# Layer 0 experts, the work done there for later layers: int16 rounding of the keys, no clip of the values, block-format limits on bfloat16 values

## The chip, the cores and the metric

The kernel runs on the 8 cores of one Trainium2 chip. Each core computes four of the 32 sequences (256 rows of 256 numbers) through all layers and works without the other cores. The metric is the time of the slowest core, in device microseconds. A core has five engines that run their own instruction queues side by side and wait for each other by semaphores: PE (TensorE, matrix products), DVE (VectorE), ACT (ScalarE), POOL (GpSimd) and SP (SyncE, which issues the transfers).

## The reference, cut to what matters

Four layers, each an attention over a context and a feed-forward part. The stage that matters here is the feed-forward part of layer 0, a mixture of experts. During it the kernel also prepares three things that depend on weights and context alone: the keys and values of layer 2's attention, and the weights of the feed-forward parts of layers 1, 2 and 3.

```python
# layer 0 experts (all experts are computed, the unused ones weighted 0)
h = silu(x @ wg_e) * (x @ wu_e);  acc = acc + h @ wd_e * w_e[:, None]

# layer 2 attention: fake quantisation of keys (per head) and values (per column)
s = maximum(max(abs(x), axis) / 127.0, 1e-08)
q = clip(round(x / s), -127.0, 127.0) * s
k = _fq_sym(k, axis=-1);  v = _fq_sym(v, axis=2)

# layer 3 feed-forward: block format of the weights, blocks of 32
sexp = floor(log2(amax of the block)) - 2
q = clip(round(x / scale_of_element) * scale_of_element, -6.0, 6.0) * exp2(sexp)
```

## The kernel before

A stage `l0f` computes the experts in 47 **blocks** of 128 hidden columns (the last has 96), numbered 0 to 46 by `b`. For each block PE makes gate and up products (L1122) and a product that spreads the experts' weights (L1126), ACT applies Silu to the gate (L1153), DVE multiplies twice (L1165 into `l0f_half`, L1168 into `l0f_hid`), and PE adds the down product two blocks later (L1134). PSUM has two buffers (`DEPTH = 2`): PE may begin the products of block b only once DVE has made `l0f_hid` of block b - 2. SP loads the weights of two blocks at a time into a ring of four places; it begins a load when PE has finished with the place.

The class `Ahead` puts the work for later layers between the blocks. After a block's own instructions each engine issues what a table gives for this `b`; the tables are written out by hand:

```python
ROUND_VALUES_AT = (0, 11)
KEYS_AT = ((1, 2, 3, 4, 5), (6, 7, 8, 9, 10), (9, 12, 13, 14, 15), (15, 17, 18, 19, 20), (21, 22, 23, 24, 25), (26, 27, 28, 29, 30), (30, 32, 33, 34, 35), (35, 37, 38, 39, 40))
MX_AT = ((0, 4, 5, 6, 7, 8), (8, 10, 12, 13, 14, 15), (17, 18, 19, 20, 21, 22), (23, 25, 26, 27, 28, 29), (31, 32, 33, 34, 36, 37), (37, 39, 40, 41, 42, 43))
```

- **Keys**, eight units: the first number is the block in which PE projects (L697), the other four are those in which DVE runs the parts of `round_keys`: read and scale, round, split in bfloat16 pieces (two parts). `Steps` makes each instruction wait for the one before it.
- **Values**, two rows: DVE takes maxima (L859), ACT scales and shifts (L775), DVE clips (L867, five blocks after the first), ACT writes them (L781).
- **Block-format weights** ("mx"), six units of 1024 columns: DVE runs the six parts of `round_mx`, the last of which writes `l0f_mx`. Before it DVE waits until the transposes of the unit before it have read `l0f_mx` (`mx_turned`).

SP's queue is in order. After the load for a finished pair of blocks it runs `Ahead.sync`: at b = 12 it waits until two mx units are made (`mx_made` 2, which is the end of DVE's block 15) and then loads the next layer-3 weights (L634); only then come the next expert weights. At b = 32 it loads the last layer-2 weights (L638), whose magnitudes ACT sums from block 36 on (L822). Transposes of finished keys, values and mx units are issued by SP too (`turn`, L719 to L731), ahead of the expert weights of that pair.

## Time and profile before

| | us |
|---|---|
| median of 3 runs | 660.66 (659.59 to 668.08) |
| profiled execution, whole | 663.06 |
| its span, slowest core (core 7) | 661.3 |
| spans of the 8 cores | 650.1 to 661.3 |
| stage of the 47 blocks on core 7 | 183.65 to 349.34 |

The profiled execution is one run: 663.06 is its time, 661.3 the stretch from the first to the last instruction of its slowest core. All times of instructions below are from core 7 and count from the span's start. A row of the timeline gives start and duration; a row of windows gives, for a stretch, how long each engine was busy in it, the granted clock of TensorE and the share of the DMA engines.

### The profile page before, as it was taken

To read this page: it belongs to the slowest core of one execution; us is meant where nothing else is said; L and a number is where in the kernel's file an instruction comes from. 1 tells how busy PE (TensorE), PEld (TensorE's weight loads), DVE (VectorE), ACT (ScalarE), POOL (GpSimd) and SP (SyncE) were. 2 spreads that over 40 slices of the span, in tenths; PEclk is the share of its full clock that TensorE was granted. 3 is DMA by queue.
4 is the path that set the end of the run, shared out by engine and by line. 5 is a ranking of instruction groups with operands and counts; after the bars stand their busy time and mean duration, and the time that the engine had idled before them with its cause. 6 is when DMAs were issued, how large, how long until landed. Compare 5 with 4: busy or idle time off the path is not lost. (4 is left out here: it accounts for less than half of the span.)

```text
span 661.3 us, 9386 instructions; the slowest of 8 cores (650.1 to 661.3 us)
## 1 busy us (share of the span) xinstructions
PE 518.1 (78%) x2984; PEld 361.9 (55%) x2984; DVE 469.1 (71%) x1188; ACT 359.0 (54%) x833; POOL 54.8 (8%) x96
## 2 busy tenths in 40 slices
PE   0899999997999887999986768677887634596643
PEld 0688888875478765887874466322222221264511
DVE  4577777775479999899875635588888828348365
ACT  6577777772374266534633434688989824123221
POOL 1122222220100000000002251000000000000000
PEclk9999999997999999999998969955555557687856
DMA  8502222450726949977931081089899932000000
GB/s 240 191 1 97 96 97 96 146 158 0 230 76 177 250 100 246 227 170 188 272 68 32 1 275 49 1 168 171 152 161 162 150 75 55 0 1 1 0 1 16
DMA packets 130657, 76.04 MB, mean 115 GB/s; under 512 B 100560, under 2 KB 126256, under 8 KB 129456
## 3 DMA queue, kind: packets, MB, share of 16 engines
q1 hardware_dynamic: 130608, 75.44, 47.4%
q8 instruction: 24, 0.39, 0.2%
q14 instruction: 25, 0.20, 0.1%
HBM read 51.57 MB, written 0.26 MB: 78 GB/s over the span
## 5 line engine op out<-in xcount | busy, mean ns | idle before, releaser
L2119 ACT ACTIVATE l2x_r<-l2x_ps_s,l2x_shift,l2x_q_scale 128x512 int16<-128x512 f32 (+1 forms) x96 | 87.2, 914 | 15.8 <-DVE l2x_shift L2150 14.5
L2134 DVE TENSOR_REDUCE l2x_top<-l2x_ps_s 128x1 f32<-128x512 f32 (+1 forms) x96 | 79.7, 863 | 14.2 <-PE l2x_ps_s L2086 13.9
L2086 PE MATMUL l2x_ps_s<-KT,l2x_QT 64*128 64x512 bf16 x128 | 66.9, 600 | 24.0 <-ACT l2x_r L2119 21.7
L1122 PE MATMUL l0f_ps_g<-HT,l0f_up 128*128 128x256 f32 (+1 forms) x188 | 49.7, 387 | 14.8 <-DVE l0f_hid L1168 9.8
L319 PE MATMUL l0x_ps<-l0x_w_buf,l0x_xs 128*128 128x256 f32 (+1 forms) x256 | 51.9, 347 | 8.7 <-ACT l0x_xs L448 6.5
L1153 ACT ACTIVATE l0f_half<-l0f_ps_g 128x256 f32<-128x256 f32 (+1 forms) x47 | 17.9, 380 | 64.4 <-PE l0f_ps_g L1122 64.4
L319 PEld LDWEIGHTS l0x_ps<-l0x_w_buf,l0x_xs 128*128 128x128 f32 x256 | 41.9, 202 | 15.2 <-issue 5.7
L1122 PE MATMUL l0f_ps_u<-HT,l0f_up 128*128 128x256 f32 (+1 forms) x188 | 49.0, 384 | 0.0
L1134 PE MATMUL l0f_ps_y<-l0f_down,l0f_hid 128*128 128x256 f32 (+1 forms) x188 | 48.1, 379 | 0.0
L1122 PEld LDWEIGHTS l0f_ps_g<-HT,l0f_up 128*128 128x128 f32 (+1 forms) x188 | 34.0, 189 | 25.0 <-issue 8.2
L386 ACT ACTIVATE l0x_normal<-l0x_ps,l0x_shift,l0x_rstd 128x128 f32<-128x128 f32 x96 | 37.0, 455 | 10.4 <-DVE l0x_shift L471 10.4
L2086 PEld LDWEIGHTS l2x_ps_s<-KT,l2x_QT 64*128 64x128 bf16 x128 | 10.3, 104 | 57.6 <-ACT l2x_r L2119 54.1
L1122 PEld LDWEIGHTS l0f_ps_u<-HT,l0f_up 128*128 128x128 f32 (+1 forms) x188 | 35.9, 191 | 5.1
L1134 PEld LDWEIGHTS l0f_ps_y<-l0f_down,l0f_hid 128*128 128x128 f32 (+1 forms) x188 | 33.0, 190 | 7.0
L458 DVE BATCH_NORM_STATS2 l0x_stats<-l0x_ps 128x6 f32<-128x128 f32 x96 | 22.1, 286 | 20.0 <-PE l0x_ps L319 15.6
L299 POOL TENSOR_TENSOR l0x_rstd<-l0x_var,minus_half 128x3 f32<-128x3 f32 x32 | 27.2, 850 | 109.3 <-DVE l0x_var L464 109.3
L365 PE MATMUL l0x_ps<-l0x_p_buf,l0x_cat 128*128 128x256 f32 x128 | 33.7, 408 | 1.5 <-DVE l0x_cat L142 1.5
L2099 PEld LDWEIGHTS l2x_ps_o<-V,l2x_rT 128*128 128x128 f16 x512 | 16.2, 105 | 29.6 <-issue 29.6
L365 PEld LDWEIGHTS l0x_ps<-l0x_p_buf,l0x_cat 128*128 128x128 f32 x128 | 24.1, 198 | 6.7 <-DVE l0x_cat L142 1.9
L1165 DVE TENSOR_TENSOR l0f_half<-l0f_half,l0f_ps_u 128x256 f32<-128x256 f32 (+1 forms) x47 | 19.7, 420 | 9.9 <-PE l0f_ps_u L1126 4.5
L2099 PE MATMUL l2x_ps_o<-V,l2x_rT 128*128 128x16 f16 x512 | 19.0, 175 | 6.8 <-DMA l2x_rT<-l2x_r 6.8
L399 ACT ACTIVATE l0x_qT<-l0x_ps,small 128x256 f32<-128x256 f32 x32 | 18.1, 564 | 10.2 <-PE l0x_ps L332 10.2
(471 smaller groups left out, 1073.8 us busy)
## 6 DMA issues: line engine op xcount, KB each, us to landing
...
```

Of the source, the lines that this page charges most:

```text
L299: nc.gpsimd.tensor_tensor(rstd[:, of(att)], var[:, of(att)], env.minus_half[:, of(att)], ALU.pow).then_inc(g("rstd_made"), 1)
L319: ins = mm(ps_ab[:, att, j:j + cnt, :], xs[:, LIN.index(lin), k, tile(m)], w[:, k, s0:s0 + cnt, :], start=(k == 0), stop=(k == KD - 1))
L365: ins = mm(ps_y[:, n, :], cat[:, m % DEPTH, c, :], p_buf[:, grp % RING, c, :], start=(m == 0 and c == 0), stop=(m == UNITS - 1 and c == 2 ...
L386: ins = nc.scalar.activation(normal[:, m % DEPTH, j, :], ps_ab[:, att, c, :], ACT.Identity, scale=rstd[:, j:j + 1], bias=shift[:, j:j + 1])
L458: nc.vector.bn_stats(stats[:, att * NORMS + c, :], ps_ab[:, att, c, :]).then_inc(g("counted"), 1)
L1122: ins = nc.tensor.matmul(ps, up[:, i % RING, 2 * k + w, j * P:j * P + r], HT[:, k, :], start=(k == 0), stop=(k == KD - 1))
L1134: ins = nc.tensor.matmul(ps_y[:, n, :], hid[0:r, s, n * P:(n + 1) * P], down[0:r, i % RING, j, :], start=(b == 0 and n == 0), stop=(b == N ...
L1165: nc.vector.tensor_tensor(half[0:r, s, :], half[0:r, s, :], ps_u[0:r, s, 0, :], ALU.mult).then_inc(half_made, 1)
L2086: ins = nc.tensor.matmul(bank_of(bank, width)[:, c:c + L2_BANK], QT[rows, h // PAIR, n * P:(n + 1) * P], KT[rows, h // PAIR, first + c:fir ...
L2099: ins = nc.tensor.matmul(ps_o[:, n, of_group * HD:(of_group + 1) * HD], rT[:, m % TURNS_OUT, t, :].bitcast(F16), V[:, t, h * HD:(h + 1) * ...
L2119: nc.scalar.activation(r[:, m % TURNS_OUT, first:first + width], bank_of(bank, width), ACT.Exp, scale=q_scale[:, n, h:h + 1], bias=shift[: ...
L2134: nc.vector.tensor_reduce(top[:, m % DEPTH, k:k + 1], bank_of(bank, width), AX.X, ALU.max).then_inc(topped, 1)
```

## The change

Three edits of what DVE does in `Ahead`; the tables, the transfers and the products stay.

1. Keys: the product with the inverse scale is written as int16 (tile `whole_keys`), in place of a float product, an addition and subtraction of a large number, and a clip. The third bfloat16 piece is written by the subtraction itself, in place of a subtraction and a cast.
2. Values: the clip on DVE is left out; ACT's last step waits for ACT's own shift instead.
3. Block format: the fourth step writes `l0f_mx` (bfloat16) directly, and the two limits are then applied in place to bfloat16 values with bfloat16 limits (tile `limits`), one instruction each. The wait for `mx_turned` stands ahead of the fourth step, formerly ahead of the sixth.

The order of DVE's instructions in blocks 5 and 6 (l0f_hid closes a block's own work; l0f_stage holds loaded weights or values, l0f_keys a unit of keys, l0f_k_parts its pieces). Before:

```order
L1165 TENSOR_TENSOR l0f_half<-l0f_half,l0f_ps_u 128x256
L1168 TENSOR_TENSOR l0f_hid<-l0f_half,l0f_ps_u 128x256
L867 TENSOR_SCALAR l0f_stage<-l0f_stage 128x2048
L903 CAST l0f_k_parts<-l0f_keys 128x32x16
L904 TENSOR_TENSOR l0f_keys<-l0f_keys,l0f_k_parts 128x512
L905 CAST l0f_k_parts<-l0f_keys 128x32x16
L926 SCALAR_TENSOR_TENSOR l0f_stage<-l0f_work,l0f_stage 128x1024
L1165 TENSOR_TENSOR l0f_half<-l0f_half,l0f_ps_u 128x256
L1168 TENSOR_TENSOR l0f_hid<-l0f_half,l0f_ps_u 128x256
L928 SCALAR_TENSOR_TENSOR l0f_stage<-l0f_work,l0f_stage 128x1024
```

and after the change:

```order
L1163 TENSOR_TENSOR l0f_half<-l0f_half,l0f_ps_u 128x256
L1166 TENSOR_TENSOR l0f_hid<-l0f_half,l0f_ps_u 128x256
L899 CAST l0f_k_parts<-l0f_keys 128x32x16
L900 TENSOR_TENSOR l0f_k_parts<-l0f_keys,l0f_k_parts 128x32x16
L927 SCALAR_TENSOR_TENSOR l0f_stage<-l0f_work,l0f_stage 128x1024
L1163 TENSOR_TENSOR l0f_half<-l0f_half,l0f_ps_u 128x256
L1166 TENSOR_TENSOR l0f_hid<-l0f_half,l0f_ps_u 128x256
L933 SCALAR_TENSOR_TENSOR l0f_mx<-l0f_work,l0f_stage 128x512 x2
```

The clip of 2048 columns and the last cast are gone, and block 6's step writes `l0f_mx` in two instructions of 512 columns.

DVE from the end of block 7 to that of block 8, the fifth and sixth steps of the first mx unit. Before:

```order
L930 TENSOR_TENSOR l0f_stage<-l0f_stage,l0f_shared 128x1024
L1165 TENSOR_TENSOR l0f_half<-l0f_half,l0f_ps_u 128x256
L1168 TENSOR_TENSOR l0f_hid<-l0f_half,l0f_ps_u 128x256
L890 TENSOR_TENSOR l0f_keys<-l0f_keys,l0f_k_inv 128x512
L891 TENSOR_SCALAR l0f_keys<-l0f_keys 128x512
L892 TENSOR_SCALAR l0f_keys<-l0f_keys 128x512
L939 TENSOR_TENSOR l0f_mx<-l0f_stage,l0f_shared 128x512 x2
L538 TENSOR_SCALAR l0f_work<-l0f_stage 128x1024
L539 TENSOR_REDUCE l0f_shared<-l0f_work 128x32
```

and after the change:

```order
L938 TENSOR_TENSOR l0f_mx<-l0f_mx,l0f_limits 128x1024
L1163 TENSOR_TENSOR l0f_half<-l0f_half,l0f_ps_u 128x256
L1166 TENSOR_TENSOR l0f_hid<-l0f_half,l0f_ps_u 128x256
L888 TENSOR_TENSOR l0f_whole_keys<-l0f_keys,l0f_k_inv 128x512
L940 TENSOR_TENSOR l0f_mx<-l0f_mx,l0f_limits 128x1024
L538 TENSOR_SCALAR l0f_work<-l0f_stage 128x1024
L539 TENSOR_REDUCE l0f_shared<-l0f_work 128x32
```

Two instructions on the keys are gone (L891, L892), and both limits now read and write `l0f_mx` in one instruction of 1024 columns each.

The diff:

```diff
--- before.py
+++ after.py
@@ -607,15 +607,17 @@
         self.stage = sb("stage", [P, 3, T_KEYS])
         self.places = [self.stage[:, j, :] for j in range(3)] + [env.late[:]]
         self.rounded, self.mx = sb("rounded", [P, T_KEYS], F16), sb("mx", [P, MX_WIDE], BF16)
-        self.work, self.shared = sb("work", [P, MX_WIDE]), sb("shared", [P, 3, MX_WIDE // MX_BLOCK])
+        self.limits = sb("limits", [P, 2, MX_WIDE // MX_BLOCK], BF16)
+        self.work, self.shared = sb("work", [P, MX_WIDE]), sb("shared", [P, 1, MX_WIDE // MX_BLOCK])
         self.v_top, self.v_inv = sb("v_top", [P, 2]), sb("v_inv", [P, KD])
+        self.whole_keys = sb("whole_keys", [P, NT, D], I16)
         self.keys, self.k_scale, self.k_inv = sb("keys", [P, NT, D]), sb("k_scale", [P, NT, L2_HEADS]), sb("k_inv", [P, NT, L2_HEADS])
         self.parts = sb("k_parts", [P, NT, L2_HEADS, L2_BASE], BF16)
         self.junk = sb("junk", [P, SUM_PIECES // 2, T_KEYS // SUM_PIECES], BF16)
         self.shifts = sb("shifts", [P, 2])
         self.sums, self.inv = sb("w_sums", [P, SUM_PIECES, 6]), sb("w_inv", [P, 6])
         names = ("k_loaded", "cleared", "l2f_loaded0", "l2f_loaded1", "l2f_loaded2", "mx_loaded0", "mx_loaded1", "mx_loaded2", "summed", "totalled", "gamma_step",
-                 "scaled", "ternary0", "ternary1", "ternary2", "ternary3", "ternary4", "ternary5", "whole", "v_made", "v_copied", "v_step", "v_shifted", "v_clipped", "v_rounded",
+                 "scaled", "ternary0", "ternary1", "ternary2", "ternary3", "ternary4", "ternary5", "whole", "v_made", "v_copied", "v_step", "v_shifted", "v_rounded",
                  "k_made", "k_read", "k_step", "parts_made", "mx_step", "mx_made", "k_turned0", "k_turned1", "v_turned0", "v_turned1", "mx_turned")
         self.sem = {"v_loaded": env.v_loaded, "l1f_loaded": env.l1f_loaded, **{name: env.sem(f"ahead_{name}") for name in names}}
 
@@ -775,7 +777,7 @@
         self.nc.scalar.activation(v, v, ACT.Identity, scale=self.v_inv[:, o:o + 1], bias=self.shifts[:, 0:1]).then_inc(self.sem["v_shifted"], 1)
 
     def whole_values(self, act, o, half):
-        act.wait_ge(self.sem["v_clipped"], o + 1)
+        act.wait_ge(self.sem["v_shifted"], 2 * o + half + 1)
         if o > 0:
             act.wait_ge(self.sem[f"v_turned{half}"], 16 * o)
         self.nc.scalar.activation(self.rounded[:, half * MX_WIDE:(half + 1) * MX_WIDE], self.half_values(o, half), ACT.Identity,
@@ -824,7 +826,7 @@
 
     def vector(self, dve, b):
         for o, first in enumerate(ROUND_VALUES_AT):
-            if b - first in (0, 1, 2, 5):
+            if b - first in (0, 1, 2):
                 self.round_values(dve, o, b - first)
         if b - 1 in TOTALS_AT:
             self.scale(dve, TOTALS_AT.index(b - 1))
@@ -861,12 +863,8 @@
             link(self.nc.vector.tensor_reduce(s, self.v_top[:], AX.X, ALU.max))
             link(ts(s, s, 1.0 / 127.0, LEAST, ALU.mult, ALU.max))
             link(self.nc.vector.reciprocal(i, s))
-        else:
-            dve.wait_ge(g["v_shifted"], 2 * (o + 1))
-            v = self.stage[:, o, :]
-            ts(v, v, ROUND + 127.0, ROUND - 127.0, ALU.min, ALU.max).then_inc(g["v_clipped"], 1)
-
-    K_LINKS = (3, 3, 3, 2)
+
+    K_LINKS = (3, 1, 3, 1)
 
     def round_keys(self, dve, u, part):
 
@@ -875,7 +873,7 @@
         link = Steps(dve, g["k_step"], sum(self.K_LINKS) * u + sum(self.K_LINKS[:part]))
         flat = lambda v: v[:].rearrange("p n h -> p (n h)")
         wide = lambda v: flat(v).unsqueeze(2).to_broadcast([P, NT * L2_HEADS, L2_HEAD])
-        heads = self.keys[:].rearrange("p n (h d) -> p (n h) d", d=L2_HEAD)
+        heads, whole = (v[:].rearrange("p n (h d) -> p (n h) d", d=L2_HEAD) for v in (self.keys, self.whole_keys))
         cuts = self.parts[:, :, :, 0:L2_PARTS * L2_HEAD].rearrange("p n h (a d) -> p (n h) a d", d=L2_HEAD)
         if part == 0:
             dve.wait_ge(g["k_made"], u + 1)
@@ -887,11 +885,9 @@
             link(ts(self.k_scale[:], self.k_scale[:], 1.0 / 127.0, LEAST, ALU.mult, ALU.max))
             link(nc.vector.reciprocal(self.k_inv[:], self.k_scale[:]))
         elif part == 1:
-            link(tt(heads, heads, wide(self.k_inv), ALU.mult))
-            link(ts(self.keys[:], self.keys[:], ROUND, -ROUND, ALU.add, ALU.add))
-            link(ts(self.keys[:], self.keys[:], 127.0, -127.0, ALU.min, ALU.max))
+            link(tt(whole, heads, wide(self.k_inv), ALU.mult))
         elif part == 2:
-            link(tt(heads, heads, wide(self.k_scale), ALU.mult))
+            link(tt(heads, whole, wide(self.k_scale), ALU.mult))
             if u == 0:
                 dve.wait_ge(g["cleared"], 1)
             else:
@@ -901,8 +897,7 @@
             link(tt(heads, heads, cuts[:, :, 0, :], ALU.subtract))
         else:
             link(nc.vector.tensor_copy(cuts[:, :, 1, :], heads))
-            link(tt(heads, heads, cuts[:, :, 1, :], ALU.subtract))
-            nc.vector.tensor_copy(cuts[:, :, 2, :], heads).then_inc(g["parts_made"], 1)
+            tt(cuts[:, :, 2, :], heads, cuts[:, :, 1, :], ALU.subtract).then_inc(g["parts_made"], 1)
 
     MX_LINKS = (2, 2, 1, 1, 1, 0)
 
@@ -911,7 +906,9 @@
         g, nc = self.sem, self.nc
         split = lambda v: v.rearrange("p (b i) -> p b i", i=MX_BLOCK)
         blocks = MX_WIDE // MX_BLOCK
-        low, high, least = (self.shared[:, j, :].unsqueeze(2).to_broadcast([P, blocks, MX_BLOCK]) for j in range(3))
+        low, high, least = (v.unsqueeze(2).to_broadcast([P, blocks, MX_BLOCK]) for v in (self.shared[:, 0, :], self.limits[:, 0, :], self.limits[:, 1, :]))
+        mx = self.mx[:]
+        by_row, by_column = (lambda v: v.rearrange("p (r k q) -> p k r q", k=KD, q=P)), (lambda v: v.rearrange("p (k r q) -> p k r q", k=KD, q=P))
         x, work = self.places[self.MX_PLACE[i // 2]][:, i % 2 * MX_WIDE:(i % 2 + 1) * MX_WIDE], self.work[:]
         link = Steps(dve, g["mx_step"], sum(self.MX_LINKS) * i + sum(self.MX_LINKS[:part]))
         if part == 0:
@@ -920,26 +917,27 @@
                 dve.wait_ge(g["mx_made"], i)
             mx_exponents(nc, link, x, work, self.shared)
         elif part == 1:
-            mx_limits(nc, link, *(self.shared[:, j, :] for j in range(3)), MX_W_LARGEST)
+            of_block = lambda v: v if i >= 4 else v.rearrange("p (k r b) -> p r k b", k=KD, b=P // MX_BLOCK)
+            low_in = self.shared[:, 0, :] if i >= 4 else self.shared[:, 0, :].rearrange("p (r k b) -> p r k b", k=KD, b=P // MX_BLOCK)
+            link(nc.vector.tensor_scalar(self.shared[:, 0, :], self.shared[:, 0, :], 0.25, 2.0 ** -126, ALU.mult, ALU.max))
+            nc.vector.tensor_scalar(of_block(self.limits[:, 0, :]), low_in, MX_W_LARGEST, None, ALU.mult)
+            nc.vector.tensor_scalar(of_block(self.limits[:, 1, :]), low_in, -MX_W_LARGEST, None, ALU.mult)
             link(nc.vector.tensor_tensor(split(work), split(work), low, ALU.max))
         elif part == 2:
             link(nc.vector.scalar_tensor_tensor(out=x, in0=work, scalar=MX_W_ROUND, in1=x, op0=ALU.mult, op1=ALU.add))
         elif part == 3:
-            link(nc.vector.scalar_tensor_tensor(out=x, in0=work, scalar=-MX_W_ROUND, in1=x, op0=ALU.mult, op1=ALU.add))
-        elif part == 4:
-            link(nc.vector.tensor_tensor(split(x), split(x), high, ALU.min))
-        else:
             if i > 0:
                 dve.wait_ge(g["mx_turned"], self.MX_TURNS[i])
             if i < 4:
-                W = MX_WIDE // KD
-                by_row = lambda v, k: v.rearrange("p (r k b i) -> p k r b i", k=KD, r=W // P, i=MX_BLOCK)[:, k]
                 for k in range(KD):
-                    low_k = self.shared[:, 2, :].rearrange("p (r k b) -> p k r b", k=KD, r=W // P)[:, k].unsqueeze(3).to_broadcast([P, W // P, P // MX_BLOCK, MX_BLOCK])
-                    ins = nc.vector.tensor_tensor(self.mx[:, k * W:(k + 1) * W].rearrange("p (r b i) -> p r b i", r=W // P, i=MX_BLOCK), by_row(x, k), low_k, ALU.max)
-                ins.then_inc(g["mx_made"], 1)
+                    ins = nc.vector.scalar_tensor_tensor(out=by_column(mx)[:, k], in0=by_row(work)[:, k], scalar=-MX_W_ROUND, in1=by_row(x)[:, k], op0=ALU.mult, op1=ALU.add)
+                link(ins)
             else:
-                nc.vector.tensor_tensor(split(self.mx[:]), split(x), least, ALU.max).then_inc(g["mx_made"], 1)
+                link(nc.vector.scalar_tensor_tensor(out=mx, in0=work, scalar=-MX_W_ROUND, in1=x, op0=ALU.mult, op1=ALU.add))
+        elif part == 4:
+            link(nc.vector.tensor_tensor(split(mx), split(mx), high, ALU.min))
+        else:
+            nc.vector.tensor_tensor(split(mx), split(mx), least, ALU.max).then_inc(g["mx_made"], 1)
 
 
 def l0_ffn(nc, a, env):
```

## Rows read from the trace of the kernel before

**Rows 1.** Windows: stretch, length, PE, PEld, DVE, ACT, POOL busy, clock, DMA share, GB/s.

```profile
185.84:245.03 59.19, 54.13 (x262) 44.76 (x261) 56.41 (x107) 29.06 (x83) 0.00 (x0) 1.00 0.57 148
245.03:261.74 16.71, 12.51 (x58) 9.41 (x56) 15.99 (x31) 12.77 (x22) 0.00 (x0) 1.00 0.90 217
261.74:302.93 41.19, 41.19 (x197) 34.97 (x198) 38.45 (x74) 18.05 (x38) 0.00 (x0) 0.96 0.83 193
302.93:341.24 38.31, 34.08 (x166) 27.90 (x165) 35.68 (x69) 19.45 (x39) 0.00 (x0) 1.00 0.84 207
183.65:349.34 165.69, 151.47 (x720) 124.82 (x720) 149.52 (x284) 83.51 (x188) 0.00 (x0) 0.99 0.71 173
```

**Rows 2.** Groups of instructions by line, DVE, 184 to 348: busy us, mean ns, idle.

```profile
L904 DVE TENSOR_TENSOR l0f_keys<-l0f_keys,l0f_k_parts 128x512 f32<-128x512 f32 x8 | 5.5, 692 | 0.3
...
L890 DVE TENSOR_TENSOR l0f_keys<-l0f_keys,l0f_k_inv 128x512 f32<-128x512 f32 x8 | 5.5, 685 | 0.0
...
L891 DVE TENSOR_SCALAR l0f_keys<-l0f_keys 128x512 f32<-128x512 f32 x8 | 3.4, 427 | 0.3
...
L905 DVE CAST l0f_k_parts<-l0f_keys 128x512 bf16<-128x512 f32 x8 | 3.4, 427 | 0.3
...
L939 DVE TENSOR_TENSOR l0f_mx<-l0f_stage,l0f_shared 128x512 bf16<-128x512 f32 x4 | 2.6, 686 | 0.0
...
L942 DVE TENSOR_TENSOR l0f_mx<-l0f_stage,l0f_shared 128x1024 bf16<-128x1024 f32 x2 | 2.4, 1222 | 0.0
...
L867 DVE TENSOR_SCALAR l0f_stage<-l0f_stage 128x2048 f32<-128x2048 f32 x2 | 2.4, 1220 | 0.0
```

**Rows 3.** Timeline of DVE: start us, us, then the instruction.

```profile
196.82 0.43 DVE L891 TENSOR_SCALAR l0f_keys<-l0f_keys 128x512 f32<-128x512 f32 x1
197.28 0.43 DVE L892 TENSOR_SCALAR l0f_keys<-l0f_keys 128x512 f32<-128x512 f32 x1
...
202.89 1.22 DVE L867 TENSOR_SCALAR l0f_stage<-l0f_stage 128x2048 f32<-128x2048 f32 x1
...
204.02 0.42 DVE L903 CAST l0f_k_parts<-l0f_keys 128x512 bf16<-128x512 f32 x1
...
245.03 0.41 DVE L1165 TENSOR_TENSOR l0f_half<-l0f_half,l0f_ps_u 128x256 f32<-128x256 f32 x1
...
262.13 1.22 DVE L928 SCALAR_TENSOR_TENSOR late<-l0f_work,late 128x1024 f32<-128x1024 f32 x1
...
318.27 0.42 DVE L1165 TENSOR_TENSOR l0f_half<-l0f_half,l0f_ps_u 128x256 f32<-128x256 f32 x1 [0.91 <-ACT l0f_half L1153]
...
341.24 0.41 DVE L1165 TENSOR_TENSOR l0f_half<-l0f_half,l0f_ps_u 128x256 f32<-128x256 f32 x1
```

**Rows 4.** Waits of the queue of SP, 184 to 350.

```profile
SPq L634 <- DVE l0f_mx L939: 11.4, 1, 11.4
```

**Rows 5.** Timeline of the queue of SP.

```profile
245.14 0.37 SPq L634 DMA_DIRECT2D l0f_stage<-in_L_ffn_w_down  x1
...
253.40 2.46 SPq L727 DMA_TRANSPOSE l3f_up<-l0f_mx  x2
255.91 0.58 SPq L971 DMA_DIRECT2D l0f_up<-in_l0f_up  x1
...
307.04 0.47 SPq L638 DMA_DIRECT2D l0f_stage<-in_l2f_outT  x1
```

**Rows 6.** Timeline of PE.

```profile
261.74 1.13 PE L1122 MATMUL l0f_ps_g<-HT,l0f_up 128*128 128x256 f32 x4 [1.98 <-DMA l0f_down<-in_l0f_down]
```

**Rows 7.** Timeline of ACT.

```profile
316.20 0.42 ACT L822 ACTIVATE l0f_junk<-l0f_stage 128x256 bf16<-128x256 f32 x1 [3.55 <-DMA l0f_stage<-in_l2f_outT]
```

**Rows 8.** Busy time in the microsecond behind the wait for weights (263 to 264).

```profile
263.00:264.00 1.00, 1.00 (x4) 0.78 (x3) 0.93 (x3) 1.00 (x2) 0.00 (x0) 0.50 1.08 365
```

**Rows 9.** Groups by line, whole span: a product whose values are all bfloat16.

```profile
L141 DVE TENSOR_TENSOR l0x_yb<-l0x_yb,l0x_pow 128x512 bf16<-128x512 bf16 x16 | 6.8, 426 | 0.5
```

**Rows 10.** The tile l0f_mx, 184 to 350: time from issue to landing.

```profile
DMA to landing us min/median/max: 2.5/3.1/4.6
```

## The prediction, made before the changed kernel ran

> **What bounds the kernel now.** The change touches only the stage of the 47 blocks, so the page's slices of 16.5 us and its chain of waits, which follows only the work that ended last, say little. I read first the busy time in windows, then the groups of instructions by line, then the timelines of DVE, SP, PE and ACT where a window's bound changes hands.
>
> The windows [rows 1] cut the stage of 165.69 us in pieces with different bounds. From 185.84 to 245.03 (blocks 0 to 15) DVE is busy 56.41 of 59.19 us, and the rest is the short gaps between its 107 instructions: DVE sets the pace, PE has 54.13. From 245.03 to 261.74 (blocks 16 to 20 on DVE) DVE still looks full, 15.99 of 16.71, but PE has only 12.51, and what ends this stretch is neither: PE starts block 22 at 261.74 after waiting 1.98 us for its weights [rows 6]. Those weights were issued at 255.91 [rows 5], and SP was late because it had stood 11.4 us in `Ahead.sync`, waiting for DVE to finish mx unit 1 [rows 4]. It went on at 245.14 [rows 5], when DVE began block 16 [rows 3]. So the start of block 22 hangs on the **end of DVE's block 15**, with a chain of transfers of 16.6 us behind it (261.74 - 245.14). From 261.74 to 302.93 (blocks 22 to 33 on PE) PE is busy 41.19 of 41.19 us: PE is the bound, DVE's 38.45 hide beside it. From 302.93 on three things follow each other. SP's last load of layer-2 weights is issued at 307.04 [rows 5], paced by PE. ACT waits for it, its first sum starts at 316.20 after 3.55 us of idling [rows 7], its Silu for block 37 stands behind these sums, and DVE can start block 37 at 318.27 only, after a wait for ACT [rows 3]. From there to block 44 at 341.24 [rows 3] DVE is the bound again; the last three blocks have no work for later layers.
>
> **The change part by part.**
> - *Keys.* Per unit three instructions go: L891 and L892, and one of the two at the end, since the subtraction (L904's kind, 692 ns) now writes the piece itself and the cast L905 falls away. Each of the three takes 427 ns [rows 2], and from the start of L891 to that of L892 it is 197.28 - 196.82 = 0.46 us [rows 3], gap included. 3 x 0.46 = 1.38 us a unit, 11.0 us for eight units. What stays is L890 with an int16 output and L894 with an int16 input. Neither form is in the trace. Both read a float operand, and the rows with a float operand take the same time whether they write float (L890, 685 ns for 512) or two-byte values (L939, 686 ns for 512) [rows 2]. I take 685 ns; the dearest neighbour, 692 ns, would cost 0.1 us over all units.
> - *Values.* The clip L867 goes, twice; the next instruction stood 204.02 - 202.89 = 1.13 us behind it [rows 3], so 2.3 us. ACT's wait for it becomes a wait for ACT's own previous step, which takes nothing from any other queue.
> - *Block format.* Per unit the limits are two instructions before and after. The fourth step and the sixth swap their shapes: for four of six units the two instructions of 512 (686 ns each, L939) now stand in the fourth step, and one of 1024 in the sixth (L942, 1222 ns) [rows 2]. So the sum is the same unless the limits, which now have bfloat16 in all three places, run faster. The slow end is L942's 1222 ns, the same operation on as many columns with the same repeated limit, but with float inputs. The fast end is L141, where all values are bfloat16 and 512 columns take 426 ns [rows 9], against 692 for 512 with floats [rows 2]; 1024 such columns then cost what 512 float ones do, 0.69 us, which saves 0.53 us an instruction, 6.4 us over twelve. L141 runs through two tiles without repeating an element; the limits read one number 32 times over. No row has both two-byte values and a repeated one, and I take the end with the same repeating operand: 1.22 us, **no gain**. The small instructions that make the limits stay three a unit.
> - *The moved wait.* Before the fourth step DVE now waits for the transposes of the unit before. The tightest place is block 20: the transposes are issued from 253.40 to 255.86 [rows 5] and land 2.5 to 4.6 us later [rows 10], by 260.5 at the latest, and the fourth step starts at 262.13 now [rows 3]. It will come up to 2 us sooner against them. A wait of a microsecond there is hidden: block 22 waits for its weights anyway. Queued behind it on DVE are only block 20's end and blocks 21 and 22.
>
> (The Trainium skill, "Vector Engine (DVE) Microarchitecture Reference", section 5.1, agrees with the end I took: it reports that a two-source instruction on two-byte values runs at one element per cycle when one element is read 16 times as one of its sources. No row here shows that; by it the block format gives nothing.)
>
> Eight units and two clips make 11.0 + 2.3 = 13.3 us less on DVE. **What of it reaches the end:**
> - Blocks 0 to 15: three units (removed instructions in blocks 3, 5, 8, 10, 13, 15) and one clip (block 5), 3 x 1.38 + 1.13 = 5.3 us. DVE is the bound, PE is 2 to 3 us of idling away from being it, and two blocks of buffer lie between them, so I count all of it: SP's wait ends 5.3 us earlier, block 22 starts 5.3 us earlier.
> - Blocks 16 to 20: one clip, and 1.38 of unit 3, 2.5 us. They lie beside the chain of transfers, which keeps its 16.6 us. PE waits for its weights that much longer: nothing.
> - Blocks 23 to 35: three units, 4.1 us, beside a PE that is full, and then beside the load that ACT waits for: nothing. PE and with it SP's load at 307.04 keep their 5.3 us.
> - Blocks 38 and 40: the last unit, 1.4 us, between 318.27 and 341.24, where DVE is the bound: counted whole.
>
> 5.3 + 1.4 = **6.7 us**. The profiled execution took 663.06 us with a span of 661.3, so it would take 656.4. It lies 2.4 us above the median of the three runs, 660.66; the same 1.0% off the median is **654.0 us**. The stages before and after the blocks have no edited instruction and keep their times.
>
> **The rivals.**
> 1. *The limits run at the two-byte rate.* For it: L141 [rows 9]. Against it: the repeated limit. Four of the twelve instructions lie before 245.03 (2.1 us more), three behind 318.27 (1.6 us more, with PE close behind). Sum about 10 us: 651. The Trainium skill, "VectorE: DVE Perf Modes", section on the perf-mode tier table, gives bfloat16 tensor_tensor in SBUF twice the float rate; taken without the condition on the step, that is this rival.
> 2. *PE is the bound at once.* In 185.84 to 245.03 PE is busy 54.13 us; DVE's new 53.9 is no longer than that. If PE's local peaks (blocks with keys and totals) don't fit under DVE's, or the transfers between 245 and 262 stretch, 1 to 3 us are left: 658 to 660. For it: 54.13. Against: PE begins 2.2 us ahead of DVE, and part of its busy time is overlap of matmuls.
> 3. *Everything gets through.* Should the transfers of 16.6 us shrink because they meet less other traffic, up to the 13.3 us arrive: 647. PE's 151.47 busy us of 165.69 put the ceiling at 14.2 us. Against it is the full PE from 261.74 to 302.93.
> 4. *Slower: TensorE's clock.* PE waits longer for weights in blocks 16 to 21, by the 2.5 us above. Behind the present wait the granted clock was 0.50, which is 1.2 GHz, in the microsecond from 263 [rows 8], and over 261.74 to 302.93 it was 0.96 [rows 1], so some 3 us at the low level (0.04 x 41.19 / 0.5). There a microsecond does half a microsecond's work. The change becomes a loss when the low level lasts 13.3 us longer than now (half of it is the 6.65 gained); with 20 us more it would be 664. For it: the longer wait. Against: in the other stretches with idling the clock stayed 1.00 [rows 1].
>
> That the change doesn't do what it says can be left aside for the keys and clips, since the instructions are gone from the queue; for the block format it is my forecast.
>
> **Chances and range.** Forecast (5 to 8.5 us gained) 0.58; rival 1 0.13; rival 2 0.16; rival 3 0.07; rival 4 0.06. The range reaches from the 651 of rival 1 with 2 us for the spread of runs to the upper case of rival 2: **649 to 660**. Outside are rivals 3 and 4 and a small part of the others. A difference under 2%, 13.2 us, is about what a measurement of this kernel cannot tell from none. Faster by more than that needs rival 3 whole or rivals 1 and 3 together: 0.06. Slower by more needs the low clock for over 39 us more: 0.02. Within: 0.92.
>
> **What the changed kernel's profile would show.** Right: L891, L892, L905 and L867's kinds gone and the groups of DVE some 13 us shorter; the limits at 1.22 us each; SP's load of the next layer-3 weights near 239.9 in place of 245.14; block 22 on PE after a longer wait for `l0f_down`, near 256.4; the stretch from there to block 34 again about 41 us and full; ACT still waiting for `in_l2f_outT`, DVE's block 37 near 313; the stage 159 us long. Wrong: limits at 0.7 us (rival 1); PE idle shares gone before 245 while DVE waits for it (rival 2); block 22 starting earlier than 16 us behind SP's load (rival 3); a granted clock of 0.5 for many microseconds (rival 4); or an int16 instruction well above 0.69 us, which would take 0.1 us from the gain for each 12 ns over the eight units.

## The result, and the profile of the changed kernel

| | before | after |
|---|---|---|
| median of 20 runs each, us | 663.53 (658.96 to 691.83) | 658.35 (654.14 to 694.21) |
| ratio of the two | | 0.992, 95% interval 0.9896 to 0.9945 |
| profiled execution, us | 663.06 (span 661.3, core 7) | 660.43 (span 658.7, core 5) |

In some executions, whatever the kernel, the cores of one die run at a lower granted clock and the time is longer (up to 704 us, in two of the four runs of e4_load_later), so the medians are of all runs and the ratios and their intervals of the undisturbed ones alone.

The change saves 5.3 us by the ratio, with an interval of 3.6 to 6.9. The forecast was 6.7 us of 663, a factor of 0.990. The 654.0 of the forecast also lies low because the median of before, 660.66 in three runs, is 663.53 in twenty.

The slowest core is another one now, so the pieces of [rows 1] are cut on core 5 at the same events: DVE's blocks 0 to 15, then to PE's block 22, to PE's block 34, to DVE's block 44, and the whole stage.

Windows of the changed kernel, core 5; columns as in [rows 1]:

```profile
190.28:244.73 54.45, 52.74 (x259) 44.70 (x258) 51.52 (x97) 28.40 (x83) 0.00 (x0) 1.00 0.62 160
244.73:263.40 18.67, 12.52 (x60) 9.94 (x58) 15.87 (x32) 13.29 (x23) 0.00 (x0) 1.00 0.82 195
263.40:304.63 41.23, 41.22 (x197) 35.12 (x198) 34.64 (x67) 18.14 (x38) 0.00 (x0) 0.96 0.83 192
304.63:342.00 37.37, 33.85 (x166) 27.98 (x165) 32.19 (x59) 19.56 (x39) 0.00 (x0) 1.00 0.88 213
188.07:350.08 162.01, 149.87 (x720) 125.53 (x720) 137.19 (x258) 83.56 (x188) 0.00 (x0) 0.99 0.73 177
```

The first stretch fell from 59.19 to 54.45 us and is still DVE's, though PE with 52.74 us is now busy a little longer than DVE with 51.52: with still less work for DVE the stretch gets shorter again (e5_plain_limits and e6_paired_limits below). The second grew from 16.71 to 18.67: PE's idling went from 4.2 to 6.15 us. The third is PE's as before. DVE has 137.19 us in the stage in place of 149.52; the stage took 162.01 in place of 165.69.

Groups of DVE by line, same core, stage only (busy us, mean ns, idle); they answer [rows 2]:

```profile
L940 DVE TENSOR_TENSOR l0f_mx<-l0f_mx,l0f_limits 128x1024 bf16<-128x1024 bf16 x6 | 7.3, 1223 | 0.1
...
L938 DVE TENSOR_TENSOR l0f_mx<-l0f_mx,l0f_limits 128x1024 bf16<-128x1024 bf16 x6 | 7.3, 1222 | 0.1
...
L900 DVE TENSOR_TENSOR l0f_k_parts<-l0f_keys,l0f_k_parts 128x512 bf16<-128x512 f32 x8 | 5.5, 692 | 0.3
...
L888 DVE TENSOR_TENSOR l0f_whole_keys<-l0f_keys,l0f_k_inv 128x512 int16<-128x512 f32 x8 | 5.5, 685 | 0.0
L890 DVE TENSOR_TENSOR l0f_keys<-l0f_whole_keys,l0f_k_scale 128x512 f32<-128x512 int16 x8 | 5.5, 681 | 0.0
```

The prices came out as taken: int16 written 685 ns and read 681, limits on bfloat16 values 1222.

Waits of SP's queue in the changed kernel's stage, core 5 (waiting for: us in total, times, longest):

```profile
SPq L636 <- DVE l0f_mx L940: 8.8, 1, 8.8
```

and those of the other engines:

```profile
ACT l0f_junk L824 <- DMA l0f_stage<-in_l2f_outT: 5.8, 1, 5.8
DVE l0f_half L1163 <- ACT l0f_half L1151: 3.6, 1, 3.6
PE l0f_ps_g L1120 <- DMA l0f_down<-in_l0f_down: 3.3, 1, 3.3
DVE l0f_k_parts L896 <- DMA KT<-l0f_k_parts: 2.3, 2, 2.1
DVE l0f_keys L882 <- PE l0f_ps_ahead L699: 1.2, 2, 0.7
```

SP waits at the same place, 8.8 us for 11.4 [rows 4]. The other waits are where time taken off DVE went: ACT waits 5.83 us for its weights (3.55 in [rows 7] on core 7, 1.79 before on this core), PE 3.33 (1.98 in [rows 6], 1.55 before on this core), and DVE waits 3.6 us for ACT, up to 2.1 for transposes and up to 0.7 for the keys' product.

A core can be early or late in its transfers, so from here on one table serves for all comparisons. It gives positions counted from PE's first product of the stage, as means over the eight cores of one profiled execution each, worked out from the timelines of every core. (It starts later than the windows, which begin with the first instruction of block 0 on any engine.) The edits are those of the next section.

| us | DVE block 16 | PE block 20 | PE block 22 | PE 22 to 23 | PE block 34 | DVE block 37 | DVE block 44 | end |
|---|---|---|---|---|---|---|---|---|
| before | 61.4 | 69.6 | 77.9 | 4.95 | 118.6 | 133.5 | 156.5 | 163.9 |
| after | 56.6 | 65.1 | 74.0 | 6.25 | 115.2 | 130.1 | 151.9 | 159.4 |
| e1_keys | 57.2 | 65.7 | 74.6 | 5.75 | 115.3 | 130.6 | 152.3 | 159.8 |
| e2_limits | 61.4 | 69.6 | 77.9 | 5.34 | 118.9 | 134.0 | 157.0 | 164.4 |
| e3_values | 60.2 | 68.6 | 77.1 | 5.35 | 117.5 | 132.7 | 155.7 | 163.1 |
| e4_load_later | 56.6 | 63.3 | 70.4 | 4.51 | 110.0 | 124.8 | 146.6 | 154.2 |
| e5_plain_limits | 54.7 | 62.8 | 71.6 | 5.34 | 111.9 | 127.0 | 147.8 | 155.5 |
| e6_paired_limits | 55.0 | 63.3 | 72.5 | 6.04 | 113.6 | 128.5 | 149.5 | 157.3 |
| e7_load_and_sums | 56.6 | 63.3 | 70.4 | 4.51 | 110.0 | 122.1 | 144.3 | 151.9 |
| e8_all | 54.8 | 62.5 | 69.7 | 4.51 | 109.2 | 121.3 | 142.9 | 150.6 |
| e9_load_later_before | 61.4 | 69.1 | 77.2 | 4.51 | 118.2 | 133.3 | 156.3 | 163.7 |
| e10_load_sums_before | 61.4 | 69.1 | 77.2 | 4.51 | 118.2 | 132.7 | 155.6 | 163.05 |

Read down "before" and "after": the gain is 4.8 us at DVE's block 16, 3.9 at PE's block 22, 2.6 at block 23, 3.4 again at block 34 and at block 37, 4.6 at block 44 and 4.5 at the end. By core it is uneven at the end, from 1.1 us (core 3) to 9.3 (core 7). At DVE's block 16 every core has gained 4.7 to 5.2 us. Most of the spread arises from there to PE's block 23, where the gains lie between 0.5 and 5.8 us. From block 34 to block 37, where ACT waits, another part comes in: core 6 loses 1.9 us there and core 7 gains 2.1.

### The profile page after: what moved, and what is told of

It reads as the page before. It is cut to its first block and busy times, and to the rows that moved or that the text cites. A ratio compares the mean times of both kernels' runs of the same rounds, so it can differ in the third digit from the quotient of the medians.

```text
span 658.7 us, 9360 instructions; the slowest of 8 cores (644.4 to 658.7 us)
## 1 busy us (share of the span) xinstructions
PE 522.3 (79%) x2984; PEld 367.6 (56%) x2984; DVE 457.4 (69%) x1162; ACT 358.6 (54%) x833; POOL 54.8 (8%) x96
## 5 line engine op out<-in xcount | busy, mean ns | idle before, releaser
L2117 ACT ACTIVATE l2x_r<-l2x_ps_s,l2x_shift,l2x_q_scale 128x512 int16<-128x512 f32 (+1 forms) x96 | 87.1, 914 | 16.0 <-DVE l2x_shift L2148 14.8
L2132 DVE TENSOR_REDUCE l2x_top<-l2x_ps_s 128x1 f32<-128x512 f32 (+1 forms) x96 | 79.7, 863 | 14.2 <-PE l2x_ps_s L2084 13.7
L319 PE MATMUL l0x_ps<-l0x_w_buf,l0x_xs 128*128 128x256 f32 (+1 forms) x256 | 54.3, 360 | 8.0 <-ACT l0x_xs L448 6.5
L319 PEld LDWEIGHTS l0x_ps<-l0x_w_buf,l0x_xs 128*128 128x128 f32 x256 | 44.0, 212 | 14.9 <-issue 5.7
L1151 ACT ACTIVATE l0f_half<-l0f_ps_g 128x256 f32<-128x256 f32 (+1 forms) x47 | 17.8, 379 | 63.3 <-PE l0f_ps_g L1120 63.3
L365 PE MATMUL l0x_ps<-l0x_p_buf,l0x_cat 128*128 128x256 f32 x128 | 35.5, 425 | 1.5 <-DVE l0x_cat L142 1.5
## 6 DMA issues: line engine op xcount, KB each, us to landing
l3x_wo<-in_l3x_o SPq DMA_DIRECT2D x1, 2048.0 KB, 13.7
```

What stands on the lines that cost most here:

```text
L319: ins = mm(ps_ab[:, att, j:j + cnt, :], xs[:, LIN.index(lin), k, tile(m)], w[:, k, s0:s0 + cnt, :], start=(k == 0), stop=(k == KD - 1))
L365: ins = mm(ps_y[:, n, :], cat[:, m % DEPTH, c, :], p_buf[:, grp % RING, c, :], start=(m == 0 and c == 0), stop=(m == UNITS - 1 and c == 2 ...
L2117: nc.scalar.activation(r[:, m % TURNS_OUT, first:first + width], bank_of(bank, width), ACT.Exp, scale=q_scale[:, n, h:h + 1], bias=shift[: ...
L2132: nc.vector.tensor_reduce(top[:, m % DEPTH, k:k + 1], bank_of(bank, width), AX.X, ALU.max).then_inc(topped, 1)
```

## The experiments

### One part of the change alone

**e1_keys**, on the kernel before, edit 1 alone:

```diff
-    K_LINKS = (3, 3, 3, 2)
+    K_LINKS = (3, 1, 3, 1)
...
-            link(tt(heads, heads, wide(self.k_inv), ALU.mult))
-            link(ts(self.keys[:], self.keys[:], ROUND, -ROUND, ALU.add, ALU.add))
-            link(ts(self.keys[:], self.keys[:], 127.0, -127.0, ALU.min, ALU.max))
+            link(tt(whole, heads, wide(self.k_inv), ALU.mult))
...
-            link(tt(heads, heads, cuts[:, :, 1, :], ALU.subtract))
-            nc.vector.tensor_copy(cuts[:, :, 2, :], heads).then_inc(g["parts_made"], 1)
+            tt(cuts[:, :, 2, :], heads, cuts[:, :, 1, :], ALU.subtract).then_inc(g["parts_made"], 1)
```

> Only the edit of the keys, on the kernel before. Theory (DVE sets the pace up to its block 15, and what it saves there moves the transfers behind it): DVE's block 16 starts 3 x 1.38 us sooner, less the 0.45 us that block 7 waits for the keys' product: 57.7 to 57.8 us after PE's first product, against 61.4 before and 56.6 with the whole change. The stage is 3 to 4.5 us shorter on the mean of the cores (163.9 before, 159.4 with the whole change), ratio 0.993 to 0.996. int16 instructions stay at 685 and 681 ns. Rival (all 11.0 us of DVE reach the end): ratio 0.983. Rival (the clip is what mattered): ratio 1.00.

Measured: 658.18 us against 663.04, ratio 0.9915 (0.9873 to 0.9957). DVE's block 16 came 4.2 us earlier, three units of 1.38 us to a tenth, the end 4.1. The keys carry nearly the whole change. Block 16 at 57.2 us lies ahead of the 57.7 to 57.8 expected, as the wait of 0.45 us in block 7 does not occur (core 5), and the ratio is a little better than the 0.993 to 0.996 expected. (The profiled execution took 664.76 us, as core 5 alone has a span of 663.0 us; the mean over the cores is 651.8. The total of a run is that of its slowest core, the table is a mean.)

**e2_limits**, on the kernel before, edit 3 alone:

```diff
-            link(nc.vector.tensor_tensor(split(x), split(x), high, ALU.min))
+            link(nc.vector.tensor_tensor(split(mx), split(mx), high, ALU.min))
...
-                nc.vector.tensor_tensor(split(self.mx[:]), split(x), least, ALU.max).then_inc(g["mx_made"], 1)
+            nc.vector.tensor_tensor(split(mx), split(mx), least, ALU.max).then_inc(g["mx_made"], 1)
```

> Only the edit of the block format, on the kernel before (keys and clip as before). Theory (the repeated limit keeps two-byte values at one element per cycle, the fourth and sixth steps swap shapes): limits at 1222 ns, DVE's block 16 at 61.4 us after the first product, stage within 0.7 us of 163.9, ratio 0.998 to 1.002. Rival (the moved wait for the transposes costs time): DVE waits ahead of the fourth step in block 20, and the stage is 1 us or more longer. Rival (block format did bring some of the 0.8%): ratio below 0.998.

Measured: ratio 1.0001 (0.996 to 1.0042); block 16 at 61.4 as before, the limits at 1222 ns. The groups of DVE by line in this run:

```profile
L946 DVE TENSOR_TENSOR l0f_mx<-l0f_mx,l0f_limits 128x1024 bf16<-128x1024 bf16 x6 | 7.3, 1222 | 0.1
```

No gain of the block-format edit shows: its instructions take as long as before, block 16 stands where it stood, and the stage is 0.5 us longer, not the 1 us or more of the first rival, whose wait ahead of the fourth step does not appear among DVE's waits on core 7. The second rival (some of the 0.8% comes from here) has nothing in the stage for it; by the times alone the interval leaves room for 0.4%.

**e3_values**, on the kernel before, edit 2 alone:

```diff
-        act.wait_ge(self.sem["v_clipped"], o + 1)
+        act.wait_ge(self.sem["v_shifted"], 2 * o + half + 1)
...
-            if b - first in (0, 1, 2, 5):
+            if b - first in (0, 1, 2):
```

> Only the clips of the values left out, on the kernel before. Theory: DVE's block 16 starts 1.1 us sooner (60.3), the second clip lies beside the transfers and brings nothing; stage 0.5 to 1.5 us shorter than 163.9 on the mean of the cores. Rival (ACT, which no longer waits for DVE, is what made the change faster): stage 2.5 us shorter or more.

Measured: block 16 1.2 us earlier, the end 0.8. There are two timed runs, of 664.92 and 697.91 us, too few and too far apart for a verdict on the total; only the positions in the stage, from the execution of 664.92 us, are used.

The parts add up at block 16 to 4.2 + 1.2 = 5.4 us, where the whole change has 4.8. The rest is the wait for the keys' product in block 7 of the changed kernel. Timeline of DVE, core 5 (start us, us, instruction, idle before it):

```profile
212.65 0.69 DVE L882 TENSOR_TENSOR l0f_keys<-l0f_ps_ahead,l0f_k_bias 128x512 f32<-128x512 f32 x1 [0.45 <-PE l0f_ps_ahead L699]
```

In e1_keys the clip of block 5 still stands ahead of it, and there is no such wait. It is the one place before block 16 where PE was the later of the two.

### Taking SP's wait away from the path

**e4_load_later**, on the kernel after: the layer-3 load, and the wait ahead of it, ten blocks later.

```diff
-L2F_LOADS_AT, MX_LOAD_AT, MX_SECOND_AT, L1X_LOADS_AT = (8, 20, 32), 12, 2, 34
+L2F_LOADS_AT, MX_LOAD_AT, MX_SECOND_AT, L1X_LOADS_AT = (8, 20, 32), 22, 2, 34
```

> The changed kernel, with SP's load of the third layer-3 weight at b = 22 instead of b = 12, so that SP no longer stands in front of the expert weights until DVE has finished block 15. Theory (this wait, and the transfers queued behind it, decide when PE starts block 22): PE starts block 22 at 70 to 71.5 us after its first product (74.0 with the change, 77.9 before, means of the cores), without waiting for weights and without the low clock behind the wait (the distance to block 23 is 4.5 us, 6.25 with the change); ACT's wait for the last layer-2 weights remains. Stage 154 to 156 us, ratio 0.984 to 0.988. Rival (the traffic of that time is the limit, whatever its order): block 22 at 73 us or later, ratio 0.991 or more. Rival (all is lost again at ACT's wait for the layer-2 weights, since these don't come sooner): block 37 of DVE at 130 as with the change, ratio 0.992.

Measured: ratio 0.9842 (0.975 to 0.9933), a wide interval as it rests on two timed runs, 650.48 and 651.16 us; stage 154.2 us, 5.2 less than after. Block 22 comes 3.6 us earlier, 22 to 23 takes 4.51 us on every core in place of 6.25, and block 34 is 5.2 us earlier. PE, core 3 (the slowest), at block 22 and at block 23:

```profile
252.28 1.10 PE L1120 MATMUL l0f_ps_g<-HT,l0f_up 128*128 128x256 f32 x4 [1.08 <-DVE l0f_hid L1166]
...
256.78 1.03 PE L1120 MATMUL l0f_ps_g<-HT,l0f_up 128*128 128x256 f32 x4
```

PE now waits for DVE there, no longer for weights. That is 256.78 - 252.28 = 4.5 us from block to block. In the changed kernel block 22's gate and up products and block 23's gate read, timeline of PE, core 5:

```profile
263.41 1.83 PE L1120 MATMUL l0f_ps_g<-HT,l0f_up 128*128 128x256 f32 x4 [3.33 <-DMA l0f_down<-in_l0f_down]
265.04 1.91 PE L1120 MATMUL l0f_ps_u<-HT,l0f_up 128*128 128x256 f32 x4
...
269.63 1.03 PE L1120 MATMUL l0f_ps_g<-HT,l0f_up 128*128 128x256 f32 x4
```

Behind the wait of 3.33 us four products take 1.83 and 1.91 us in place of 1.03 to 1.10, and block 23 follows after 6.2 us. The windows of that core show why; the 0.50 behind POOL's 0.00 is the granted clock:

```profile
264.00:265.00 1.00, 1.00 (x3) 0.76 (x3) 0.72 (x1) 0.00 (x0) 0.00 (x0) 0.50 1.10 345
265.00:266.00 1.00, 1.00 (x4) 0.77 (x3) 0.00 (x0) 0.72 (x2) 0.00 (x0) 0.50 1.03 316
266.00:267.00 1.00, 1.00 (x5) 0.63 (x4) 0.00 (x0) 1.00 (x2) 0.00 (x0) 0.50 2.82 108
267.00:268.00 1.00, 1.00 (x6) 0.90 (x6) 0.60 (x2) 0.74 (x1) 0.00 (x0) 0.95 0.33 76
```

Three microseconds at 0.50, which is 1.2 GHz, cost 1.7 us (6.2 - 4.5). Before the change, 22 to 23 took 6.2 us on cores 6 and 7 and 4.5 on the others; after it, 4.5 on core 6 alone and 5.9 to 7.6 on the rest. Core 6 did not escape either: there the clock had fallen already at block 20, behind a wait of 2.66 us for weights, and the whole stretch from DVE's block 16 to PE's block 22 has a mean clock of 0.90. Core 0 has such a stretch both before and after (0.91).

**e9_load_later_before**: the same line in the kernel before.

> The kernel before, with only SP's load of the third layer-3 weight at b = 22 instead of b = 12 (the edit of e4). Theory (before the change DVE's blocks 16 to 20 last about as long as the transfers, so this edit had little to give there: 0.5 to 1 us of wait and the low clock of some cores): PE starts block 22 at 76.9 to 77.3 us after its first product on every core (77.9 mean before), distance to block 23 4.5 us, stage 162.5 to 163.2 us against 163.9 (mean of the cores), ratio 0.995 to 1.000. Rival (the order of SP's loads is worth as much without the change as with it, 5 us): stage 159 us, ratio 0.992 or less.

Measured: ratio 0.9979 (0.994 to 1.0017); the stage 0.2 us shorter. Before the change the wait in SP's queue was all but free: without it block 22 starts 0.7 us sooner (77.2 for 77.9), and DVE and the sums take most of that back. It is the change that makes SP's wait dear.

### The next thing that waits: ACT's sums

In e4_load_later ACT waits longer for the last layer-2 weights. Waits of that run, core 3:

```profile
ACT l0f_junk L824 <- DMA l0f_stage<-in_l2f_outT: 7.2, 1, 7.2
...
DVE l0f_half L1163 <- ACT l0f_half L1151: 5.2, 1, 5.2
```

**e7_load_and_sums**, e4_load_later with the sums and what follows from them one block later:

```diff
-SUMS_AT, TOTALS_AT = (0, 2, 5, 16, 26, 36), (6, 28, 38)
+SUMS_AT, TOTALS_AT = (0, 2, 5, 16, 26, 37), (6, 28, 39)
...
-TERNARY_AT = (17, 12, 20, 29, 34, 40)
+TERNARY_AT = (17, 12, 20, 29, 34, 41)
```

> The kernel of e4_load_later with ACT's sums of the last layer-2 weights, their total and their ternary steps each one block later (37, 39, 41 in place of 36, 38, 40). Theory (in e4 ACT's wait for these weights held DVE's block 37, at 124.8 us): block 37 of DVE at 122 to 123, with ACT's wait gone or under 0.5 us; the 2 to 2.7 us arrive at the end, stage 151 to 152.5 us against 154.2, ratio 0.979 to 0.983. Rival (PE or DVE holds block 37 anyway): block 37 at 124 to 125, ratio as e4. Rival (the wait only moves one block further): ACT idles as long in block 37, stage as e4.

Measured: 652.7 us in four runs, ratio 0.9838 (0.9793 to 0.9883), the stage 151.9, 2.3 less than e4_load_later, all of it between block 34 and block 37 (14.8 us became 12.1), with 0.4 given back by block 44. The sums' wait, timeline of ACT, core 0 (the slowest):

```profile
307.11 0.42 ACT L824 ACTIVATE l0f_junk<-l0f_stage 128x256 bf16<-128x256 f32 x1 [1.41 <-DMA l0f_stage<-in_l2f_outT]
```

So ACT's wait is not under 0.5 us, as expected, on every core: it is 1.41 us here and up to 2.36 (core 3). But it no longer decides when DVE starts block 37, which follows block 34 after 12.04 or 12.05 us on seven cores.

**e10_load_sums_before**: both table edits in the kernel before.

> The kernel before with the edits of e7 (later load, later sums). Theory (DVE is then the bound from block 0 to block 44, and the change takes 13.3 us off it): stage 162.5 to 163.2 us, ratio 0.994 to 1.000; against e7's 151.9 us the change is then worth about 11 us, in place of the 4.5 us that it brought with SP's and ACT's waits in place. Rival (ACT's wait cost the kernel before as well, 2 us or more): stage 161 us or less.

Measured: ratio 0.995 (0.9918 to 0.9983), the stage 163.05. That closes a square of four, ends of the stage:

| | tables as they were | load and sums later | |
|---|---|---|---|
| without the change | 163.9 | 163.05 | 0.85 |
| with the change | 159.4 | 151.9 | 7.5 |
| what the change gives | 4.5 | 11.15 | |

Of the 13.3 us that the prediction took off DVE 11.15 reach the end when neither SP nor ACT stands in between, and 4.5 when both do.

### The price of the limits

**e5_plain_limits**, on the kernel after: minimum and maximum of the tile with itself, the limits left out.

```diff
-            link(nc.vector.tensor_tensor(split(mx), split(mx), high, ALU.min))
+            link(nc.vector.tensor_tensor(mx, mx, mx, ALU.min))
...
-            nc.vector.tensor_tensor(split(mx), split(mx), least, ALU.max).then_inc(g["mx_made"], 1)
+            nc.vector.tensor_tensor(mx, mx, mx, ALU.max).then_inc(g["mx_made"], 1)
```

> The changed kernel, with the tile itself in place of the repeated limits in both limit instructions (min and max of a tile with itself: the limits of the block format are left out). Theory (the repeated limit keeps two-byte values at the slow rate): L938 and L940 take 0.69 us in place of 1.222, DVE's block 16 starts 4 x 0.53 = 2.1 us sooner, at 54.5 us after the first product (56.6 with the change), and about 2 us of it stay at the stage's end (159.4 with the change). Rival (writing in place, or the minimum itself, is what is slow): 1.22 us still, block 16 at 56.6.

Measured in one run: 660.2 us as a whole, and in the groups of DVE by line

```profile
L938 DVE TENSOR_TENSOR l0f_mx<-l0f_mx 128x1024 bf16<-128x1024 bf16 x6 | 4.1, 688 | 0.1
```

688 ns for 1222: neither the minimum itself nor writing in place is slow. What is gone is the repeated operand, and with it the second tile; the next experiment keeps the second tile. Block 16 comes 1.9 us earlier than after, the stage ends 3.9 earlier. The whole time of one run does not show this; runs of one kernel differ by that much.

**e6_paired_limits**, on the kernel after: each limit stored twice side by side, and the tile read in pairs, so that the last step of every operand goes over two neighbours.

```diff
+        high, least = (self.limits[:, j].unsqueeze(2).to_broadcast([P, blocks, MX_BLOCK // 2, 2]) for j in range(2))
+        in_pairs = lambda v: v.rearrange("p (b i t) -> p b i t", i=MX_BLOCK // 2, t=2)
...
-            link(nc.vector.tensor_tensor(split(mx), split(mx), high, ALU.min))
+            link(nc.vector.tensor_tensor(in_pairs(mx), in_pairs(mx), high, ALU.min))
```

> The changed kernel with each limit stored twice, side by side, so that the innermost step of the limits is 1 over two elements and the repetition is one dimension further out; two more small instructions a unit. Theory: 0.69 us for each limit instruction, as with no repetition at all; less 0.2 us a unit for the small ones, block 16 at 54.7 to 55.0, stage 157 to 158.5 us (mean of the cores), ratio 0.987 to 0.991. Rival (any repetition keeps the slow rate): 1.22 us, block 16 at 57.0, ratio 0.993.

Measured: 658.03 us, ratio 0.9934 (0.9901 to 0.9966), no better than the change itself and outside the 0.987 to 0.991 expected. Groups of DVE by line:

```profile
L941 DVE TENSOR_TENSOR l0f_mx<-l0f_mx,l0f_limits 128x1024 bf16<-128x1024 bf16 x6 | 4.1, 688 | 0.1
...
L896 DVE CAST l0f_k_parts<-l0f_keys 128x512 bf16<-128x512 f32 x8 | 3.4, 427 | 4.6 <-DMA KT<-l0f_k_parts 4.5
...
L926 DVE TENSOR_SCALAR l0f_limits<-l0f_shared 128x32 bf16<-128x32 f32 x12 | 2.2, 185 | 0.2
```

The limits themselves fall to 688 ns with the second tile in place, so the price lay in how it was repeated. That is 12 x 0.535 = 6.4 us, and 12 more small instructions of 185 ns take 2.2 back. So 4.2 us go from DVE. 1.6 us of it stand at block 16 (55.0 for 56.6), 1.5 at block 22, 2.1 at the end of the stage. DVE idles 4.5 us in all ahead of L896 on the core shown (core 3), where it waits for transposes of keys, against 2.3 on core 5 of the changed kernel; some of these are issued behind SP's late load. That the timed runs show none of the 2.1 us against the change is within the interval of 0.0065. (The Trainium skill, "Vector Engine (DVE) Microarchitecture Reference", section 5.1, says that two-byte two-source instructions go double only where the innermost step of every operand is one, and that rows of two elements suffice; 1222 ns in e2_limits and 688 here agree.)

**e8_all**: e7_load_and_sums with the pairs of e6_paired_limits.

> The changed kernel with the later load (e4), the later sums (e7) and the paired limits (e6). Theory (DVE and PE are now nearly even, PE's products set a floor near 147 to 149 us): DVE has 5 us less than in e7, of which PE lets through 1 to 2.5: stage 149 to 151 us, ratio 0.976 to 0.981, under both kernels. Rival (DVE is still the bound): all 5 us arrive, stage 147, ratio 0.973. Rival (PE is the bound already in e7): nothing, ratio as e7.

Measured: 651.86 us (649.94 to 652.92) against 663.37, ratio 0.9827 (0.9805 to 0.9849). This is the best of all, 11.5 us under before and about 6 under after. Its stage takes 150.6 us. On core 0 PE is busy for 147.65 us of it and waits for DVE for 2.9: here PE is the bound nearly everywhere, and of the time that the pairs take off DVE 1.3 us reach the end.

## Why the prediction was right, and where it missed

The sign, the range and the mechanism held. The size at the end, 6.7 us, was 4.5 in the profiled stages and 5.3 in the timed runs. By steps:

- **Prices: right.** 685 and 681 ns for the int16 forms, 1222 for the limits; three units gave 4.2 us in e1_keys (3 x 1.38 = 4.14), one clip 1.2 in e3_values (1.13), block format 0.0 in e2_limits. DVE's busy time fell 12.3 us between the two cores shown; the forecast of 13.3 counts the gaps between instructions too.
- **"I count all of it" for blocks 0 to 15: 5.3 forecast, 4.8 measured.** PE's local peak in block 7 took 0.45. That is rival 2, at a tenth of its feared size.
- **"The chain of transfers keeps its 16.6 us": this step failed.** It was taken from one core as a constant, and is none. From DVE's block 16 to PE's block 22 the cores show 15.8 to 18.1 us before and 15.9 to 19.0 after, on the mean 16.5 and 17.3. Part of the 16.5 was not transfers at all: in e9_load_later_before, where SP does not stop ahead of those weights, the stretch takes 15.8 us on every core, which is DVE's own pace, and in e4_load_later 13.7. So before the change PE began block 22 at most 2.3 us behind what DVE allowed; after it DVE is 2.1 us faster there and the transfers are not. The gain fell from 4.8 to 3.9 us on the mean, and by 2.4 us on core 5, where the stretch grew from 16.27 to 18.67 us. Queue of SP in the changed kernel, core 5:

```profile
244.84 0.37 SPq L636 DMA_DIRECT2D l0f_stage<-in_L_ffn_w_down  x1
245.26 0.55 SPq L969 DMA_DIRECT2D l0f_up<-in_l0f_up  x1
245.86 2.09 SPq L972 DMA_DIRECT2D l0f_down<-in_l0f_down  x1
248.06 6.03 SPq L724 DMA_TRANSPOSE KT<-l0f_k_parts  x2
254.52 2.50 SPq L729 DMA_TRANSPOSE l3f_up<-l0f_mx  x2
257.07 0.58 SPq L969 DMA_DIRECT2D l0f_up<-in_l0f_up  x1
```

  and in the kernel before, same core:

```profile
242.91 0.60 SPq L974 DMA_DIRECT2D l0f_down<-in_l0f_down  x1
243.62 5.61 SPq L722 DMA_TRANSPOSE KT<-l0f_k_parts  x2
```

  Most of what core 5 lost went into issuing the one load of `l0f_down` behind the large load: 2.09 us in place of 0.60. The same holds by core. After the change it takes 1.80 to 2.23 us on cores 0, 3, 5 and 6, whose stretches are the longest (17.8 to 19.0 us), and 0.60 to 0.62 on the others (15.9 to 16.8). Before, it took 2.00 us on core 0 alone (18.1 us), 1.05 on core 4 and 0.60 to 0.62 on the rest. The two transposes behind it are slow to issue in both kernels, 5.4 to 6.1 us on every core. They too get faster where the large load does not stand ahead of them: 2.60 to 2.65 us in e4_load_later. Queue of SP, core 3:

```profile
240.01 2.60 SPq L724 DMA_TRANSPOSE KT<-l0f_k_parts  x2
...
246.31 0.57 SPq L969 DMA_DIRECT2D l0f_up<-in_l0f_up  x1
```

- **"PE waits for its weights that much longer: nothing": mis-sized, through the clock of rival 4.** The longer wait was expected and came (3.33 us on core 5, where it was 1.55 before). Its consequence was given 0.06 and priced for a loss only. As a mechanism it came true in small: 22 to 23 takes 6.25 us for 4.95, 1.3 us, of which 0.8 came back by block 34. From block 23 to block 34 PE needs 35.0 us when nothing holds it. After the change every core takes that; before it five of the eight took 35.7 to 36.5, as PE still waited for DVE there. The prediction read core 7, where PE had fallen behind by its low clock and was full; so its "PE is the bound" from block 22 on did not hold on those cores. Block 34 stood at 3.4 us and not at 5.3. e4_load_later shows it: without the wait for weights all cores take 4.51, and the gain at block 34 is 8.6 us.
- **Blocks 23 to 35: nothing, right on the mean but for these 0.8 us.** Block 34 to block 37 takes 14.9 us before and after; what DVE saves goes into ACT's wait for `in_l2f_outT`, 1.5 to 3.7 us before and 3.3 to 6.4 after. By core the stretch took 14.5 to 15.5 us before, of which 14.5 is DVE's own pace (e10_load_sums_before), and 13.2 to 16.4 after. e7_load_and_sums takes the wait off the path and shows the 2.7 us it held back.
- **Blocks 38 and 40: 1.4 forecast, 1.2 measured** (block 37 to block 44, 23.0 to 21.8). Seven cores gain 1.2 to 1.4 us. Core 4 gains nothing; its TensorE was granted 0.61 on the mean from 322 to 328, within that stretch. No run shows what it would have taken at the full clock.

One reading of [rows 1] was off as well: PE was said to be "2 to 3 us of idling" from being the bound in blocks 0 to 15, where the row has 59.19 - 54.13 = 5.1 us. The new stretch is 54.45 us and not the 53.9 forecast.

The sum of the shown terms is 5.3 - 0.5 - 0.9 - 1.3 + 0.8 + 1.2 = 4.6, against 4.5 at the end. Rival 1 (limits at the two-byte rate) is out by 1222 ns. Rival 3 (everything gets through) was out as the kernel stood, and is nearly true once both waits are moved: 11.15 of 13.3. The full PE from block 22 to 34, which the prediction set against it, does not stand in the way: with SP's wait away it starts 3.6 us earlier and, at the full clock, takes 39.6 us in place of 41.2.

What is not settled: why the load of `l0f_down` is issued in 0.6 us on one core and in 2.2 on another, and how much of the longest stretches (cores 0 and 6) is the clock that fell at block 20. The DMA engines are 0.8 busy or more there on every core of the changed kernel, and no experiment took one of the transfers out. e4_load_later moved the large load and so ended SP's wait and the crowding behind it together; which of the two weighs more it cannot say. It shows that the chain stops mattering: in it PE's block 22 starts at the same place on all cores to 0.2 us.
